# Soft mixture of experts around a state-space mixer: fp16 parts and DMA transposes for tokens and slots, dispatch moved behind the w1 product

### What does this kernel compute?

```python
# mixture, twice; xn and se are normalised tokens and slot embeddings
logits   = einsum('bsd,etd->bset', xn, se)
dispatch = softmax(logits, axis=1)                      # over the 256 tokens
slots    = einsum('bsd,bset->betd', xn, dispatch)
h        = gelu(slots @ w1)                             # 128 -> 512
processed = h @ w2                                      # 512 -> 128
combine  = softmax(logits.reshape(b, s, e * t), axis=-1)  # over the 512 slots
out      = einsum('bnd,bsn->bsd', processed, combine)
# whole
x = x + 0.5 * mixture(layernorm(x))
x = x + clip(mixer(layernorm(x)) + layernorm(x), -10, 10)   # mixer: projections, long convolution, gate
x = x + 0.5 * mixture(layernorm(x))
```

### What was edited?

Tokens and slots are no longer transposed by TensorE. GpSimd splits them in fp16 high and low parts (tokens were so split already, for dispatch), and the queue of SyncE turns the parts by DMA (five blocks of 128x128 for the tokens, eight for the slots). The logits and the w1 product take the fp16 parts, with scales that keep them in range; ScalarE undoes the scales in the exponentials and the GELU. The copies and subtractions that made fp32r parts on ScalarE and VectorE are gone. The w1 product makes its tiles in the order 1, 2, 0, 3, and the dispatch product stands right behind it, ahead of the logits; VectorE normalises the slots ahead of the row maximum.

```diff
+        HORDER = (1, 2, 0, 3)
...
+            def transpose_slots(base, n):
+                if base + n > 0:
+                    sp.wait_ge(h_ps[HORDER[-1]], base + n)
+                sp.wait_ge(slp_s, base + n + 1)
+                sp.dma_start_transpose(sT[:, :, :, :].rearrange("p a s n -> p (a s) n"),
+                                       slp[:, :, :, :].rearrange("p a s d -> p (a s d)")).then_inc(sT_s, 16)
+            def transpose_tokens(base, n):
+                if base + n > 0:
+                    sp.wait_ge(LT_ps, base + n)
+                sp.wait_ge(xnp_s, base + n + 1)
+                sp.dma_start_transpose(xT[:, :, :], xnp[:, n % 2, XPAD:XPAD + 5 * D]).then_inc(xT_s, 16)
+            def turns(base, i):
+                if 0 <= i + 1 < NB:
+                    transpose_slots(base, i + 1)
+                    transpose_weights(base, i + 1)
+                if 0 <= i + 3 < NB:
+                    transpose_tokens(base, i + 3)
...
+            def slot_parts(base, i, has):
+                if has(1):
+                    pool.wait_ge(slots_s, i + (base + 2))
+                    pool.tensor_tensor(slp[:, 0, :, :], slots_n[:, :, :],
+                                       zero[:, 0:1].unsqueeze(2).to_broadcast([P, ST, D]), ALU.add).then_inc(slh_s, 1)
+                    pool.wait_ge(slh_s, i + (base + 2))
+                    pool.tensor_tensor(slp[:, 1, :, :], slots_n[:, :, :], slp[:, 0, :, :], ALU.subtract)\
+                        .then_inc(slp_s, 1)
...
-                if has(1):
-                    act.wait_ge(sT_ps, i + (base + 2))
-                    act.activation(sTh[:, :], bankS[:, 0, :], ACT.Copy).then_inc(sTh_s, 1)
...
-                if has(3):
-                    act.wait_ge(xT_ps, i + (base + 4))
-                    act.activation(xTh[:, :], bankT[:, base // NB, 0:SEQ], ACT.Copy).then_inc(xTh_s, 1)
...
-                if has(1):
-                    dve.wait_ge(sTh_s, i + (base + 2))
-                    dve.tensor_tensor(sTl[:, :], bankS[:, 0, :], sTh[:, :].bitcast(F32), ALU.subtract).then_inc(sT_s, 1)
...
-                if has(3):
-                    dve.wait_ge(xTh_s, i + (base + 4))
-                    dve.tensor_tensor(xTl[:, :], bankT[:, base // NB, 0:SEQ], xTh[:, :].bitcast(F32),
-                                      ALU.subtract).then_inc(xT_s, 1)
...
                     split3(pe, h_bank(k), w1h[:, k * P:(k + 1) * P], w1l[:, k * P:(k + 1) * P],
-                           sTh[:, :], sTl[:, :]).then_inc(h_ps[k], 1)
+                           sT[:, 0, :, :].rearrange("p s n -> p (s n)"),
+                           sT[:, 1, :, :].rearrange("p s n -> p (s n)")).then_inc(h_ps[k], 1)
...
                 for t in range(TT):
-                    e = split3(pe, bankL[:, t, :], xTh[:, t * P:(t + 1) * P], xTl[:, t * P:(t + 1) * P],
+                    e = split3(pe, bankL[:, t, :], xT[:, 3 * t, :], xT[:, 3 * t + 1, :],
                                seh[:, :], sel[:, :])
...
                 if has(0):
                     pe.wait_ge(gelu_s[1], i + (base + 1))
                     pe.wait_ge(gelu_s[2], i + (base + 1))
...
                 if has(0):
-                    hidden(base, i, has, range(2))
+                    hidden(base, i, has, HORDER[:2])
                 if side and not first:
                     project_gated(i, has)
                 if has(0):
-                    hidden(base, i, has, range(2, HT))
+                    hidden(base, i, has, HORDER[2:])
+                if has(1):
+                    dispatch(base, i, nxt, has)
                 if has(2):
                     logits(base, i, has)
...
                 if has(2):
                     logits_by_slot(base, i, has)
-                if has(1):
-                    dispatch(base, i, nxt, has)
                 if has(0):
                     project(base, i, 0)
...
-                if has(1):
-                    pe.wait_ge(slots_s, i + (base + 2))
-                    for s in range(ST):
-                        e = pe.transpose(bankS[:, 0, s * P:(s + 1) * P], slots_n[:, s, :], ident[:, :])
-                    e.then_inc(sT_ps, 1)
                 if has(0):
                     project(base, i, 2)
-                if has(3):
-                    turn_tokens(base, i, has)
```

More of the change, by code:

```diff
@@ L57 @@
 WIDE = 32768.0
+WTOP = 2048.0
 SHIFT = math.log(HALF)
@@ L80, in macaron_kernel @@
     KP = 384
+    XPAD = 16
     XCH = 8
@@ L103, in macaron_kernel @@
         flip = sb("flip", [P, P])
-        w1h = sb("w1h", [P, HID], F32R)
-        w1l = sb("w1l", [P, HID], F32R)
+        w1h = sb("w1h", [P, HID], F16)
+        w1l = sb("w1l", [P, HID], F16)
         w2s = sb("w2s", [P, HT, D])
-        seh = sb("seh", [P, SLOTS], F32R)
-        sel = sb("sel", [P, SLOTS], F32R)
+        seh = sb("seh", [P, SLOTS], F16)
+        sel = sb("sel", [P, SLOTS], F16)
         inT = sb("inT", [P, 2 * D])
@@ L137, in macaron_kernel @@
         cscale = sb("cscale", [P, 1])
+        lscale = sb("lscale", [P, 1])
+        nlscale = sb("nlscale", [P, 1])
+        rlscale = sb("rlscale", [P, 1])
+        lshift = sb("lshift", [P, 1])
+        hscale = sb("hscale", [P, 1])
         colmax = sb("colmax", [P, ST], F32)
@@ L151, in macaron_kernel @@
         E_dl = sb("E_dl", [P, TT, SLOTS], F16, ffn)
[L152 to L155, removed]
+        E_c = sb("E_c", [P, TT, SLOTS], F32, ffn)
         hT = sb("hT", [P, HT, SLOTS], F32, ffn)
         E_cT = sb("E_cT", [P, 2, 2, TT, ST, P], F16, ffn)
-        E_c = sb("E_c", [P, TT, SLOTS], F32, ffn)
-        sTh = sb("sTh", [P, SLOTS], F32R, ffn)
-        sTl = sb("sTl", [P, SLOTS], F32R, ffn)
+        sT = sb("sT", [P, 2, ST, P], F16, ffn)
+        slp = sb("slp", [P, 2, ST, D], F16, ffn)
         slots_n = sb("slots_n", [P, ST, D], F32, ffn)
+        xT = sb("xT", [P, 5, P], F16, ffn)
+        xn = sb("xn", [P, TT, D], F32, ffn)
         procl = sb("procl", [P, ST, D], F16, ffn)
@@ L188, in macaron_kernel @@
         b2 = sb("b2", [P, 1], F32, setup)
+        f2 = sb("f2", [P, 1], F32, setup)
+        rf = sb("rf", [P, 1], F32, setup)
+        gw = sb("gw", [P, 1], F32, setup)
+        gmax = sb("gmax", [P, 1], F32, setup)
+        gabs = sb("gabs", [P, D], F32, setup)
         rb = sb("rb", [P, 1], F32, setup)
@@ L244, in macaron_kernel @@
         se_sum, se_floor, se_scale, se_row = (sem(n) for n in ("se_sum", "se_floor", "se_scale", "se_row"))
-        seT_ps, se_s, w1h_s, w1_s = (sem(n) for n in ("seT_ps", "se_s", "w1h_s", "w1_s"))
+        seT_ps, se_s, w1_s = (sem(n) for n in ("seT_ps", "se_s", "w1_s"))
         wsum_s, bound_ps, b2_s, rb_s, w2_s = (sem(n) for n in ("wsum_s", "bound_ps", "b2_s", "rb_s", "w2_s"))
@@ L255, in macaron_kernel @@
         mbn_s, mag_s, mvar_s = (sem(n) for n in ("mbn_s", "mag_s", "mvar_s"))
-        xn_s, xT_ps, xTh_s, xT_s = (sem(n) for n in ("xn_s", "xT_ps", "xTh_s", "xT_s"))
+        xn_s, xT_s = sem("xn_s"), sem("xT_s")
         xnh_s, xnp_s = sem("xnh_s"), sem("xnp_s")
@@ L267, in macaron_kernel @@
         slots_ps, rslot_s = sem("slots_ps"), sem("rslot_s")
-        slots_s = sem("slots_s")
-        sT_ps, sTh_s, sT_s = (sem(n) for n in ("sT_ps", "sTh_s", "sT_s"))
+        slots_s, slh_s, slp_s, sT_s = (sem(n) for n in ("slots_s", "slh_s", "slp_s", "sT_s"))
         h_ps = [sem(f"h{k}_ps") for k in range(HT)]
@@ L299, in h_bank, with xn_part, landed @@
             return (bankA[:, :], bankS[:, 0, :], bankS[:, 1, :], bankP[:, :])[k]
+        HORDER = (1, 2, 0, 3)
+        def xn_part(p, hl):
+            v = xnp[:, p, XPAD + hl * D:XPAD + (hl + 4) * D].rearrange("p (a c) -> p a c", c=D)
+            return bass.AP(v.tensor, v.offset, [v.ap[0], [3 * D, TT], [1, D]])
+        def landed(base, i, k):
+            return i * 16 + 16 * (base + k + 1)
         def i_is(i, n):
@@ L396, in _ @@
                     sp.dma_start(obias[:, :], out_b.partition_broadcast(P)).then_inc(w_io, 16)
-            for n in range(NB):
-                transpose_weights(0, n)
+            for n in range(-2, NB):
+                turns(0, n - 1)
                 if n == 8:
@@ L416, in _ @@
                     load_toeplitz(c, part)
-            for n in range(NB):
-                transpose_weights(NB, n)
+            for n in range(-2, NB):
+                turns(NB, n - 1)
                 if n > 1:
@@ L468, in w1_parts @@
                 pool.wait_ge(w_w1, 32)
-                link(pool.tensor_tensor(w1g[:, :], raw_w1[:, :], gxcol[:, :].to_broadcast([P, HID]), ALU.mult))
-                pool.wait_ge(w1h_s, 1)
-                pool.tensor_tensor(w1l[:, :], w1g[:, :], w1h[:, :].bitcast(F32), ALU.subtract).then_inc(w1_s, 1)
+                pool.wait_ge(rb_s, 1)
+                link(pool.tensor_tensor(gw[:, :], gxcol[:, :], rf[:, :], ALU.mult))
+                link(pool.tensor_tensor(w1g[:, :], raw_w1[:, :], gw[:, :].to_broadcast([P, HID]), ALU.mult))
+                link(pool.tensor_tensor(w1h[:, :], w1g[:, :], zero[:, 0:1].to_broadcast([P, HID]), ALU.add))
```

(76 more changed lines are left out.)

30 lines of the change are left out of this document (16 added, 14 removed).

### What did one profiled run look like?

The page is one execution under the profiler, slowest core; times in us unless marked ns, Lnnn a source line. Parts: engine busy times, 40 slices in busy tenths (PEclk is TensorE's granted clock), DMA queues, the critical chain, the costliest instruction groups (busy, mean ns, idle before and its releaser), DMA issues.

```text
span 973.1 us, 24230 instructions
## 1 busy us (share of the span) xinstructions
PE 906.5 (93%) x8853; PEld 832.9 (86%) x8853; DVE 746.6 (77%) x1981; ACT 677.6 (70%) x1130; POOL 526.3 (54%) x629
## 2 busy tenths in 40 slices
PE   2789999999999999999874699999999999999997
PEld 2679889999999999999774588999999999999987
DVE  4868887877787778776452778888888888888873
ACT  3568877778777777777343467777777777777763
POOL 3667886555655565555303555666555555666530
PEclk9899999999999999999978699999999999999999
DMA  8312213432342112221693122122222221222222
GB/s 197 74 24 44 44 26 72 86 79 57 79 86 43 34 31 43 43 38 27 152 261 88 22 44 50 41 52 54 54 54 51 51 54 41 45 54 54 54 56 39
DMA packets 186955, 60.83 MB, mean 63 GB/s; under 512 B 135457, under 2 KB 186785, under 8 KB 186913
## 3 DMA queue, kind: packets, MB, share of 16 engines
q1 hardware_dynamic: 186480, 60.14, 29.4%
q10 hardware_dynamic: 432, 0.13, 0.1%
HBM read 22.31 MB, written 4.39 MB: 27 GB/s over the span
## 4 chain that ended last, share of the span: by engine, by line
PE 85%; DVE 7%; issue 4%; POOL 2%; ACT 1%; DMA 1%; DVEq 0%; POOLq 0%; ACTq 0%
PE bankP L1128 22%; PE bankS L1118 8%; PE bankA L1019 5%; PE bankL L319 3%; PE bankL L321 3%; PE bankL L320 3%; PE bankT L1091 3%; PE bankS L319 3%; PE bankS L320 3%; PE bankS L321 3%; PE bankL L1099 3%; PE bankS L1219 3%; PE bankA L1022 3%; PE bankT L1174 2%; PE bankA L319 2%
## 5 line engine op out<-in xcount | busy, mean ns | idle before, releaser
L1128 PE MATMUL bankP<-w2s,hT 128*128 128x128 f32 x2048 | 275.5, 278 | 0.0
L1128 PEld LDWEIGHTS bankP<-w2s,hT 128*128 128x128 f32 x2048 | 248.2, 192 | 0.0
L521 POOL TENSOR_TENSOR scale_x<-floor_var,mhalf 128x2 f32<-128x2 f32 x64 | 44.8, 701 | 224.6 <-DVE floor_var L843 224.3
L544 POOL TENSOR_TENSOR E_cp<-E_c,E_cp 128x1024 f16<-128x1024 f32 x64 | 137.1, 2142 | 5.1
L924 DVE TENSOR_REDUCE rowmax<-bankL 128x2 f32<-128x1024 f32 x64 | 78.4, 1225 | 68.4 <-PE bankL L321 68.3
L663 ACT ACTIVATE E_dh<-bankL 128x512 f16<-128x512 f32 x128 | 69.5, 595 | 78.6 <-PE bankL L1099 78.6
L655 ACT ACTIVATE E_c<-bankL,nrowmax 128x512 f32<-128x512 f32 x128 | 80.9, 683 | 38.6 <-DVE nrowmax L926 38.1
L655 ACT ACT_TABLE_LOAD x61 | 78.3, 1283 | 34.5 <-DVE nrowmax L926 33.9
L936 DVE TENSOR_REDUCE colmax<-bankT 128x4 f32<-128x1024 f32 x64 | 78.3, 1224 | 16.2 <-PE bankT L1091 14.6
L978 DVE TENSOR_TENSOR E_dl<-bankL,E_dh 128x512 f16<-128x512 f32 x128 | 82.1, 683 | 2.6 <-ACT bankL L670 1.6
L534 POOL TENSOR_TENSOR xnh<-xn,zero 128x256 f16<-128x256 f32 x64 | 39.4, 615 | 82.3 <-DVE xn L959 82.2
(11 more groups left out here) (307 smaller groups left out, 2577.0 us busy)
## 6 DMA issues: line engine op xcount, KB each, us to landing
toep_early<-resp_dram SPq DMA_DIRECT2D x20, 512.0 KB, 5.3
toep_late<-resp_dram SPq DMA_DIRECT2D x12, 512.0 KB, 7.1
x<-in_L_attn_x SPq DMA_DIRECT2D x8, 512.0 KB, 7.3
out_x<-x SPq DMA_DIRECT2D x32, 128.0 KB, 1.8
E_cT<-E_cp SPq DMA_TRANSPOSE x64, 4.3
raw_w<-in_L_ffn_w SPq DMA_DIRECT2D x2, 256.0 KB, 6.3
raw_se<-in_L_ffn_slot_embeds SPq DMA_DIRECT2D x1, 256.0 KB, 6.4
resp_dram<-raw_w SPq DMA_DIRECT2D x1, 192.0 KB, 2.8
```

The source lines that it names most:

```text
L544: pool.tensor_tensor(E_cp[:, par, 1, :, :], E_c[:, :, :], E_cp[:, par, 0, :, :], ALU.subtract)\
L1128: e = pe.matmul(bankP[:, s * D:(s + 1) * D], hT[:, k, s * P:(s + 1) * P], w2s[:, k, :], start=(k == 0 and s == 0), stop=(k == HT - 1), ski ...
```

### How long did it take before?

| | |
|---|---|
| median of 3 runs | 977.56 us (975.45 to 977.57) |
| profiled execution: its own time | 975.31 us |
| its span | 973.1 us, granted clock 0.971 |
| busy: TensorE, VectorE, ScalarE, GpSimd | 906.5, 746.6, 677.6, 526.3 us |
| first w1 matmul of a batch to that of the next, first mixture stage | 304.08 to 317.91 us |
| TensorE busy from 200 to 440 us and from 660 to 900 us | 240.0 us and 240.0 us |

### What did the forecast say?

The prediction took TensorE to bound both mixture stages. Saved work of 1.1 us per batch against the new waits left +0.6 us in the first stage and +0.3 us in the second, times 32 each: +29 us, about 1005 us, range 960 to 1025.

### Faster or slower?

The edit cost 12.2% of the run time.

The kernel after takes 1096.59 us (median of 4 runs, 1091.35 to 1098.32), the kernel before 976.99 us beside it: a ratio of 1.1218 with a 95% interval of 1.1177 to 1.1259. That is 120 us more; 1005 us was forecast, with 1025 us as the upper end.

What follows compares the result with a forecast made beforehand.

Steps and rivals of the forecast that it cites:

- slower, 0.75: Whole kernel: chance 0.75 that the change makes it slower, against 0.20 for faster and 0.05 for within 0.3%.
- two waits: TensorE, each batch: dispatch waits for two GELUs, and the column-maximum subtraction waits with one w2 quarter as cover.
- 0.65 us at the GELUs: First stage: w1 product over at 2.65 us, second GELU at 3.3 us; in the second stage a product fills most.
- 1.0 us at the subtraction: Column maximum ready 1.9 us after the last column logits, 0.89 us covered; slightly more for the combine exponentials.
- TensorE's work shrinks by 1.1 us per batch: Both stages: slot transposes 0.44 us, token transposes about half that, eighteen products some 0.35 us, column logits about 0.1 us.
- One term of its sum: TensorE's eighteen 512-column products: fp16 at an estimated 0.215 us in place of 0.24 us each, giving back some 0.35 us.
- GpSimd and the queue have room: GpSimd gains 2.2 us of slot splitting and the queue two transposes; both were said to have room.
- The strongest other way named in the prediction: Row and column maxima come earlier, one wait vanishes, 0.4 us per batch are kept: 952 us; faster had chance 0.20.

### Why was the prediction wrong?

The direction was right (slower, 0.75), the size was not: 28 us more were forecast and 120 us measured, outside the range of 960 to 1025 us.

The main cause of the loss is the new place of dispatch. Moved alone into the kernel before, it takes 976.36 to 1076.71 us. Behind the w1 product it has to wait for the GELUs of the two hidden tiles whose PSUM banks it overwrites, and between the column logits and the subtraction of the column maximum it leaves only 0.9 us of TensorE work, where VectorE needs 1.9 us to deliver the maximum. TensorE had been busy all the time, so every wait adds to the time.

The other new parts, taken together, saved work and lengthened these waits. Distances of starts on TensorE in steady batches, in us, with dispatch moved alone and in the kernel after (means of the two sorts of batch that take turns; second stage: batches without a fall of the clock):

| stretch | first stage, moved alone | first stage, after | second stage, moved alone | second stage, after |
|---|---|---|---|---|
| subtraction of the column maximum | 0.44 | 0.67 | 0.50 | 0.67 |
| from there to the w1 product | 4.44 | 3.86 | 3.53 | 2.95 |
| w1 product and wait for the GELUs | 3.42 | 3.52 | 3.48 | 3.58 |
| dispatch | 1.34 | 1.37 | 1.34 | 1.37 |
| token logits, to the combine product | 1.91 | 1.73 | 1.48 | 1.30 |
| combine product | 1.34 | 1.37 | 1.35 | 1.37 |
| column logits | 0.56 | 0.44 | 0.56 | 0.44 |
| w2 quarter and wait for the subtraction | 2.04 | 2.20 | 2.11 | 2.64 |
| period | 15.49 | 15.17 | 14.35 | 14.32 |

Against the move alone they saved 0.88 us per batch in both stages and cost 0.55 us in the first and 0.85 us in the second, nearly all of it in the waits.

- **That TensorE bounds the kernel before, and that dispatch gets two waits, about 1.65 us per batch in the first stage and 1.4 us in the second: right for the move alone.** With it the period rose by 1.66 and 1.42 us. The sum agrees better than its parts: in the first stage 0.65 us at the GELUs and 1.0 us at the subtraction were forecast, and 0.53 us (3.42 less the 2.89 us that the w1 product took before) and 1.15 us (2.04 less 0.89) came.
- **That TensorE's work shrinks by 1.1 us per batch: right.** The transposes, the token logits and the column logits give 0.58, 0.18 and 0.12 us against the move alone, in both stages. The w1 product is 0.3 us shorter too (2.58 us in place of 2.89), but dispatch behind it waits for the GELUs; the prediction had counted that wait from the shorter product. One term of its sum doesn't come out of its own figures: eighteen products from 0.24 to 0.215 us give 0.45 us and not 0.35; with the 0.232 us at which they follow one another after the first it is 0.31 us.
- **The size of the two waits in the changed kernel: this is the step that failed.** The prediction read when the GELUs and the column maximum are ready from the kernel before, let what the change puts on ScalarE, VectorE and GpSimd move neither of them, and wrote that GpSimd and the queue have room. In the first stage of the kernel after the wait is 0.94 us at the GELUs (3.52 less 2.58), where 0.65 was forecast, and 1.54 us at the subtraction (2.20 less 0.89, and 0.23 between its matmuls), where 1.0 was forecast. Both stages have about 2.5 us of waits in each batch in place of 1.65 and 1.4 us, and so the period rose by 1.34 and 1.39 us in place of 0.6 and 0.3.
- **Of this, 0.33 us per batch are the scales, shown by a run.** The scales that ScalarE now reads from SBUF make each 512-element exponential and GELU 0.08 to 0.09 us longer; with constants instead, in VectorE's scaling of the column maximum too (0.24 us in place of 0.36 us), the period is 0.33 us shorter in both stages. Of it 0.18 us is at the GELUs and the rest at the subtraction. The Trainium skill has the same amount in "ScalarE: Activation LUTs", section "What ACT_TABLE_LOAD costs": about 93 ns for each operand given by a pointer; the trace agrees, with 599 to 683 ns for the GELU.
- **The rest is read from the trace, not tested.** VectorE's scaling of the row maximum grew from 0.17 to 0.77 us in the first stage and 0.65 us in the second, because it is held until GpSimd's new slot subtraction ends. In every second batch ScalarE's table load and both exponentials stand behind it, and they end after the column maximum. In the second stage the column maximum's reduction starts 0.4 us later for it in each batch (0.68 us behind the start of the w2 quarter in place of 0.27). What the hold is worth in time stays open; a run with the scaling as another VectorE instruction, which was held as well, took 1094.67 us and so settles nothing. That GpSimd had room was true of its busy time, and said nothing of whom it holds up.
- **The granted clock was not thought of.** In ten periods of the second stage TensorE's clock fell to 1.2 GHz after a wait, which cost 1.62 us each, 16 us in all. The kernel before shows 1.00 throughout that stage. Both changes that shortened the waits, constants as scales and a second w2 quarter in front of the subtraction (1032.30 us), showed none of these drops.
- **"The queue has room" held in the loops but not at the start.** The first token transpose stands behind six loads of x, and the first column maximum came 13.7 us later.

Summed up: 1005 us, with 59 us for periods longer than forecast (0.74 and 1.09 us, 32 times each), 16 us of clock and 14 us at the start, is 1094 us; measured 1096.59 us. This is bookkeeping of measured periods: of the 59 us the run with constants explains 21, and the others are argued from the trace.

The strongest other way named in the prediction, that one of the two waits vanishes, did not happen: TensorE lost 38 us to the GELUs and 112 us at the subtraction. Nor is the move a plain mistake of the change: with dispatch put back and the rest kept, the kernel took 1166.54 us, because splitting the slots on GpSimd and turning them by DMA takes 5.7 us, and the w1 product then waits for them in each batch.

### What carries over to other kernels?

When the bounding engine is filled to the last tenth of a microsecond, look at each block of its work for what it covers, before moving it: here the 1.39 us of dispatch had covered what became a wait of 1.0 us in each batch. And when a change brings new waits, don't size them from the durations of the kernel before: go along the chain that ends each wait with the new instructions on it, the small ones that get longer and the ones held by a neighbour engine too, and count the waits' effect on the clock.

### What did the runs show of the hardware?

- In the second stage of the kernel after the granted clock fell from 2.4 to 1.2 GHz in ten batches. The longest single wait of TensorE from 700 to 900 us was 1.62 us; in the batch shown the waits ahead of the fall were 1.56 and 0.27 us. The same waits (1.55 and 0.27 us) were followed by no drop at 872 us. In the first stage, with waits of up to 1.2 us from 200 to 440 us, it did not fall, nor in the second stage of the run with constants as scales, where the longest wait was 1.5 us.
- A VectorE instruction on 128x2 elements took 0.17 us in the kernel before and 0.76 to 0.77 us beside a GpSimd subtraction of 128x512 elements, ending with it, as a tensor-scalar with or without a scale from SBUF and as a scalar-tensor-tensor. VectorE's reduction of a PSUM bank beside the same GpSimd work kept its 1.22 us.
- A DMA transpose of eight 128x128 fp16 blocks landed 3.2 us after its issue, one of five blocks 2.6 us and one of sixteen 4.4 us (medians in the kernel after); with the split on GpSimd the turn of the slots took 5.7 us (338.29 to 343.98 us, with dispatch put back).
